# Causal convolution of the recurrence stage moved from VectorE taps to four shifted matrix products, and high and low parts of two ReLU stages taken from PSUM

## The diff under test

In stage 7 the four taps of the convolution are multiplied into the input weights once (`Wtap`, in `norm_stage`, from a new row of an input tensor), and each half chunk is then four fp32 products of these weights with the normed input, shifted by 0 to 3 columns, added up in PSUM; ScalarE takes a tanh and a scaled copy from there. The input product, its copy, the carried columns and all taps on ScalarE and VectorE are gone. The product `conv` stands in the plan beside `gate`, and the second half's pieces move back by one step in part. In stages 4 and 8 the high part is written by ScalarE's ReLU straight from PSUM for every unit, then the negated bias is added to it (by ScalarE; for every fourth unit of stage 8 by VectorE), and VectorE gets the low part from PSUM in one instruction, max(psum, -bias) less that. GpSimd has no part in the split of these two stages any more, and a PSUM bank is given back when the low part is there, where it was given back after the ReLU.

```diff
+        high, low = Sig(sem("s4_high"), order), Sig(sem("s4_low"), order)
+        q_act = Sig(sem("s4_high_unbiased"), order)
...
-                        e.wait_ge(*relu(back(a, 5)))
+                        e.wait_ge(*low.at(back(a, 5)))
...
-                if step == "up" and not odd(a):
+                if step == "up":
                     e.wait_ge(*up_pe.at(a))
-                    if nth[a] >= 4:
-                        e.wait_ge(*low(back(a, 4)))
-                    act(rb[nth[a] % 4], PS[nth[a] % 5], ACT.Relu, bias=bias1(a[1])).then_inc(*r_act(a))
-                elif step == "parts" and odd(a):
-                    e.wait_ge(*r_dve.at(a))
                     if nth[a] >= 6:
                         e.wait_ge(*dn_pe.at(back(a, 6)))
-                    acopy(hb[nth[a] % 6][0], rb[nth[a] % 4]).then_inc(*c_act(a))
+                    act(hb[nth[a] % 6][0], PS[nth[a] % 5], ACT.Relu, bias=bias1(a[1])).then_inc(*high(a))
+                elif step == "parts":
+                    e.wait_ge(*high.at(a))
+                    e.wait_ge(*wsum.at("nb"))
+                    if nth[a] >= 4:
+                        e.wait_ge(*low.at(back(a, 4)))
+                    act(rb[nth[a] % 4], hb[nth[a] % 6][0].bitcast(F32), ACT.Identity, bias=nbias(a[1])).then_inc(*q_act(a))
...
+            ts(nb1[:, 0:8], w("fb1"), -1.0, None, ALU.mult).then_inc(*wsum("nb a"))
+            ts(nb1[:, 8:12], w("sb1"), -1.0, None, ALU.mult).then_inc(*wsum("nb"))
+            e.wait_ge(*wsum.at("nb"))
...
-                elif step == "up" and odd(a):
-                    e.wait_ge(*up_pe.at(a))
-                    if nth[a] >= 4:
-                        e.wait_ge(*low(back(a, 4)))
-                    ts(rb[nth[a] % 4], PS[nth[a] % 5], bias1(a[1]), 0.0, ALU.add, ALU.max).then_inc(*r_dve(a))
                 elif step == "parts":
-                    h, l = hb[nth[a] % 6]
-                    r = rb[nth[a] % 4]
-                    if not odd(a):
-                        e.wait_ge(*r_act.at(a))
-                        if nth[a] >= 6:
-                            e.wait_ge(*dn_pe.at(back(a, 6)))
-                        copy(h, r).then_inc(*c_dve(a))
-                    if not third(a):
-                        e.wait_ge(*high(a))
-                        minus(l, r, h).then_inc(*s_dve(a))
+                    e.wait_ge(*q_act.at(a))
+                    if nth[a] >= 6:
+                        e.wait_ge(*dn_pe.at(back(a, 6)))
+                    stt(hb[nth[a] % 6][1], PS[nth[a] % 5], nbias(a[1]), rb[nth[a] % 4], ALU.max, ALU.subtract).then_inc(*low(a))
...
-                            o = back(a, 5)
-                            e.wait_ge(*(mo_rdve if odd(o) else mo_ract).at(o))
+                            e.wait_ge(*low(back(a, 5)))
...
+                elif step == "up":
                     e.wait_ge(*mo_up.at(a))
+                    if nth[a] >= NH:
+                        e.wait_ge(*mo_down.at(back(a, NH)))
+                    act(hb[nth[a] % NH][0], ups[nth[a] % 5], ACT.Relu, bias=B1[:, unit(a)]).then_inc(*mo_high(a))
...
+                elif step == "parts" and a[3] < 3:
+                    e.wait_ge(*mo_high.at(a))
+                    e.wait_ge(*mo_nb.at("nb"))
                     if nth[a] >= 4:
                         e.wait_ge(*low(back(a, 4)))
-                    act(rb[nth[a] % 4], ups[nth[a] % 5], ACT.Relu, bias=B1[:, n:n + 1]).then_inc(*mo_ract(a))
-                elif step == "parts" and (k == 6 or odd(a)):
-                    e.wait_ge(*mo_rdve.at(a))
-                    if nth[a] >= NH:
-                        e.wait_ge(*mo_down.at(back(a, NH)))
-                    acopy(hb[nth[a] % NH][0], fb[nth[a] % 3] if k == 6 else rb[nth[a] % 4]).then_inc(*mo_hact(a))
+                    act(rb[nth[a] % 4], hb[nth[a] % NH][0].bitcast(F32), ACT.Identity, bias=nB1[:, unit(a)]).then_inc(*mo_qact(a))
...
+            if k == 8:
+                ts(nB1, B1, -1.0, None, ALU.mult).then_inc(*mo_nb("nb"))
+                e.wait_ge(*mo_nb.at("nb"))
...
+                elif step == "parts" and k == 8:
+                    if a[3] == 3:
+                        e.wait_ge(*mo_high.at(a))
+                        if nth[a] >= 4:
+                            e.wait_ge(*low(back(a, 4)))
+                        ts(rb[nth[a] % 4], hb[nth[a] % NH][0].bitcast(F32), nB1[:, unit(a)], None, ALU.add).then_inc(*mo_qdve(a))
+                    e.wait_ge(*(mo_qdve if a[3] == 3 else mo_qact).at(a))
+                    if nth[a] >= NH:
+                        e.wait_ge(*mo_down.at(back(a, NH)))
+                    stt(hb[nth[a] % NH][1], ups[nth[a] % 5], nB1[:, unit(a)], rb[nth[a] % 4], ALU.max, ALU.subtract).then_inc(*mo_ldve(a))
...
+            tt(g3(Wtap, 4), g3(Wtap, 4), w("inT").unsqueeze(1).to_broadcast([128, 4, 256]), ALU.mult).then_inc(*taps_ready("taps"))
+
+        def sync(e):
+            e.wait_ge(s_fence, 4 * begun)
+            nc.sync.dma_start(Wtap, vecs_d[2:3, :].partition_broadcast(128)).then_inc(s_conv, 16)
+        return dict(pe=pe, dve=dve, act=scalar, sync=sync)
...
         def prepare(i):
             yield [("open", (i, 0))]
-            yield [("gate", (i, 0))]
-            yield [("last", (i, 0)), ("open", (i, 1))]
-            yield [("shut", (i, 0)), ("gate", (i, 1))]
-            yield [("last", (i, 1))]
+            yield [("gate", (i, 0)), ("conv", (i, 0))]
+            yield [("conv_out", (i, 0))]
+            yield [("shut", (i, 0)), ("open", (i, 1))]
+            yield [("gate", (i, 1)), ("conv", (i, 1))]
+            yield [("conv_out", (i, 1))]
...
+                takers.append(("skip", a))
-        let_go = {"skip": gt_dve, "in": in_act, "rank": rk_dve, "bc": bc_dve, "delta": ab_act, "output": res_dve}
+        let_go = {"skip": gt_dve, "conv": ev_act, "rank": rk_dve, "bc": bc_dve, "delta": ab_act, "output": res_dve}
...
                     i, x = a
                     bank_free(e, "skip", a)
                     mm(bank("skip", a), tile(skT, x), ch(XK, i)).then_inc(*sk_pe(a))
-                    bank_free(e, "in", a)
-                    mm(bank("in", a), tile(inT, x), ch(XK, i)).then_inc(*in_pe(a))
+                elif step == "conv":
+                    i, x = a
+                    bank_free(e, "conv", a)
+                    for back in range(4):
+                        o = 512 * i - back
+                        wt = Wtap[:, (3 - back) * 256 + 128 * x:(3 - back) * 256 + 128 * x + 128]
+                        if i % 2:
+                            r = mm(pr, wt, XK[:, o:o + 512], back == 0, back == 3)
+                        else:
+                            r = mm(pr[:, back:512], wt, XK[:, 512 * i:o + 512], back == 0, back == 3)
+                    r.then_inc(*cv_pe(a))
...
                 if step == "open":
                     i, x = a
                     sk = ch(sets[i % 2][0], x)
-                    cx = carx[:, 3 * x:3 * x + 3]
                     e.wait_ge(*sk_pe.at(a))
                     set_free(e, i)
                     act(sk, bank("skip", a), ACT.Tanh, scale=0.5).then_inc(*sk_act(a))
-                    if i:
-                        e.wait_ge(*t3_dve.at((i - 1, x)))
-                        e.wait_ge(*cx_act.at((i - 1, x)))
-                    acopy(xe[x][:, 0:3], zero if i % 2 == 0 else cx).then_inc(*xe_act(a))
-                    e.wait_ge(*in_pe.at(a))
-                    acopy(xe[x][:, 3:515], bank("in", a)).then_inc(*in_act(a))
-                    e.wait_ge(*in_act.at(a))
-                    acopy(cx, xe[x][:, 512:515]).then_inc(*cx_act(a))
+                elif step == "conv_out":
+                    i, x = a
+                    e.wait_ge(*cv_pe.at(a))
+                    set_free(e, i)
+                    act(ch(sets[i % 2][1], x), pr, ACT.Tanh, scale=0.5, bias=cb[:, x:x + 1]).then_inc(*xt_act(a))
                     if i:
                         e.wait_ge(*dl_dve.at(i - 1))
-                    act(ch(ev, x), xe[x][:, 0:512], ACT.Identity, scale=cw[:, 4 * x:4 * x + 1], bias=cb[:, x:x + 1]).then_inc(*cv_act(a))
-                elif step == "last":
-                    i, x = a
-                    e.wait_ge(*t3_dve.at(a))
-                    act(ch(sets[i % 2][1], x), ch(ev, x), ACT.Tanh).then_inc(*xt_act(a))
+                    act(ch(ev, x), pr, ACT.Identity, scale=0.5, bias=cb[:, x:x + 1]).then_inc(*ev_act(a))
...
-            def tap(a, j):
-                i, x = a
-                v = ch(ev, x)
-                return stt(v, xe[x][:, j:j + 512], cw[:, 4 * x + j:4 * x + j + 1], v, ALU.mult, ALU.add)
...
             for step, a in plan:
                 if step == "gate":
@@ -2329,17 +2323,10 @@
                     sk = ch(sets[i % 2][0], x)
                     e.wait_ge(*sk_act.at(a))
                     stt(sk, sk, 1.0, bank("skip", a), ALU.add, ALU.mult).then_inc(*gt_dve(a))
-                    e.wait_ge(*cv_act.at(a))
-                    tap(a, 1).then_inc(*t1_dve(a))
-                    e.wait_ge(*t1_dve.at(a))
```

(87 more changed lines are left out.)

21 lines of the change are left out of this document (8 added, 13 removed).

## The computation

```python
def _L1_ffn_ref(x, gate_w, w1, b1, w2, b2, sw1, sb1, sw2, sb2):      # stage 4
    ...
    h = jax.nn.relu(jnp.einsum('end,edh->enh', masked, w1) + b1[:, None, :])
    expert_out = jnp.einsum('enh,ehd->end', h, w2) + b2[:, None, :]
    routing_output = expert_out.sum(axis=0)
    shared = jax.nn.relu(xf @ sw1 + sb1) @ sw2 + sb2

def _L3_attn_ref(resid, norm_w, skip_w, in_w, conv_w, ...):           # stage 7
    x = resid * lax.rsqrt(jnp.mean(resid * resid, -1, keepdims=True) + EPS) * norm_w
    skip = x @ skip_w.T
    xe = x @ in_w.T
    xt = xe.transpose(0, 2, 1)
    xc = lax.conv_general_dilated(xt, conv_w, window_strides=(1,), padding=[(D_CONV - 1, 0)],
                                  feature_group_count=conv_w.shape[0])   # D_CONV = 4
    xs = jax.nn.silu((xc + conv_b[None, :, None]).transpose(0, 2, 1))
    delta = jax.nn.softplus(xs @ wd1.T @ wd2.T + wd2_b)
    ...
    def step(h, inp):
        h = jnp.exp(d_l[:, :, None] * A) * h + (d_l * x_l)[:, :, None] * b_l[:, None, :]
        return h, jnp.einsum('ben,bn->be', h, c_l)
    ...
    return resid + ((ys + xs * W_D) * jax.nn.silu(skip)) @ out_w.T

def _L3_ffn_ref(x, Wr, br, W1, b1, W2, b2):                            # stage 8
    ...
    h = jax.nn.relu(jnp.einsum('bth,ehf->betf', x, W1) + b1[None, :, None, :])
    y = jnp.einsum('betf,efh->beth', h, W2) + b2[None, :, None, :]
    return jnp.einsum('bte,beth->bth', gate, y)
```

## The kernel as it stood

| | |
|---|---|
| median of 3 runs | 2961.39 us (2960.09 to 2972.28) |
| the profiled execution's own time | 2971.4 us |
| its span in the trace | 2969.6 us |
| busy, whole span | PE 83%, DVE 73%, ACT 42%, POOL 33% |
| granted TensorE clock, mean | 0.911 |

### One profiled run, no edit

How to read it: one execution, slowest core, us unless ns; L and a number is a source line. 1 busy time by engine, 2 the same in 40 slices (tenths; PEclk the granted TensorE clock), 3 DMA queues, 4 the chain that set the end, 5 groups by cost and what they waited for, 6 DMA issues and landing times.

```text
span 2969.6 us, 34723 instructions
## 1 busy us (share of the span) xinstructions
PE 2466.0 (83%) x12034; PEld 1751.8 (59%) x12034; DVE 2159.7 (73%) x3859; ACT 1261.5 (42%) x2802; POOL 988.2 (33%) x787
## 2 busy tenths in 40 slices
PE   6677778697999999999699995677777775899998
PEld 2554556576888888888567773222222223667676
DVE  6637556897666666665666664788888897799997
ACT  4221232334444444443355554544444443444444
POOL 1000010232222222222045550444444451466664
PEclk8668899898999999999799996888888898999999
DMA  3000000000000000000100000111111120000001
GB/s 164 0 1 1 1 1 1 1 1 15 1 1 1 1 1 1 1 1 1 58 1 1 1 1 15 54 56 51 50 44 56 58 75 1 1 1 1 1 1 29
DMA packets 25136, 55.56 MB, mean 19 GB/s; under 512 B 2544, under 2 KB 6656, under 8 KB 24448
## 3 DMA queue, kind: packets, MB, share of 16 engines
q1 hardware_dynamic: 24928, 53.32, 5.4%
q0 software_dynamic: 32, 0.02, 0.0%
HBM read 50.96 MB, written 2.36 MB: 18 GB/s over the span
## 4 chain that ended last, share of the span: by engine, by line
PE 46%; DVE 27%; issue 13%; POOL 7%; ACT 6%; DMA 0%; DVEq 0%; POOLq 0%; PEldq 0%; PEld 0%; ACTq 0%; SPq 0%
PE ps L190 43%; DVE TMP L206 5%; DVE TMP L2380 5%; PE ps L197 3%; POOL TMPr L210 3%; POOL XT L210 3%; DVE TMP L209 3%; DVE TMPr L206 3%; ACT TMP L201 2%; DVE TMPr L205 2%; POOL TMP L210 2%; DVE XK L206 1%; ACT TMP L202 1%; DVE TMP L207 1%; ACT TMPr L204 1%
## 5 line engine op out<-in xcount | busy, mean ns | idle before, releaser
L190 PE MATMUL ps<-TMPr 128*128 128x512 f32 (+6 forms) x3976 | 1059.5, 412 | 137.5 <-DVE TMP L206 63.4
L190 PEld LDWEIGHTS ps<-TMPr 128*128 128x128 f32 (+4 forms) x3976 | 734.8, 191 | 498.9 <-issue 151.3
L210 POOL TENSOR_TENSOR TMP<-TMP 128x512 f32<-128x512 f32 (+2 forms) x400 | 461.6, 1169 | 961.2 <-ACT TMP L201 443.9
L190 PE MATMUL ps<-TMP 128*128 128x65 f32 (+4 forms) x4320 | 526.3, 289 | 1.2 <-DVE TMP L205 0.5
L190 PEld LDWEIGHTS ps<-TMP 128*128 128x128 f32 (+3 forms) x4320 | 478.9, 191 | 61.7 <-issue 19.9
L201 ACT ACTIVATE TMP<-ps,W 128x256 f32<-128x256 f32 (+2 forms) x560 | 307.5, 590 | 456.6 <-PE ps L190 227.4
L190 PE MATMUL ps<-TMP,W 128*128 128x512 f32 (+5 forms) x720 | 407.7, 691 | 107.4 <-DVE TMP L209 51.4
L206 DVE TENSOR_TENSOR TMP<-ps,TMP 128x512 f32<-128x512 f32 (+1 forms) x514 | 301.0, 611 | 120.3 <-ACT TMP L201 67.3
L190 PEld LDWEIGHTS ps<-TMP,W 128*128 128x128 f32 (+3 forms) x720 | 130.2, 204 | 289.6 <-issue 213.9
L210 POOL TENSOR_TENSOR TMPr<-XK,TMPr 128x512 fp32r<-128x512 f32 (+1 forms) x132 | 194.7, 1477 | 282.4 <-ACT TMPr L204 282.4
L210 POOL TENSOR_TENSOR TMPr<-TMP,TMPr 128x512 fp32r<-128x512 f32 x96 | 126.6, 1320 | 265.2 <-ACT TMPr L204 265.2
(11 more groups left out here) (172 smaller groups left out, 2924.1 us busy)
## 6 DMA issues: line engine op xcount, KB each, us to landing
TMP<-rows SPq DMA_DIRECT2D x128, 256.0 KB, 3.2
W<-wp SPq DMA_DIRECT2D x1, 4124.0 KB, 13.7
W<-wp SPq DMA_DIRECT2D x1, 3072.0 KB, 25.1
W<-wp SPq DMA_DIRECT2D x1, 2136.5 KB, 18.3
XT<-xT SPq DMA_DIRECT2D x4, 512.0 KB, 5.5
out<-XK SPq DMA_DIRECT2D x8, 256.0 KB, 2.3
W<-wp SPq DMA_DIRECT2D x1, 1993.0 KB, 13.8
W<-wp SPq DMA_DIRECT2D x1, 903.0 KB, 9.4
```

The source lines that it names most:

```text
L190: return nc.tensor.matmul(out, lhsT, rhs, start=start, stop=stop, **k)
L210: gtt = lambda o, a, b, op: nc.gpsimd.tensor_tensor(o, a, b, op)
```

## Expected

The prediction took VectorE to pace stage 7's scan and TensorE to be near its bound in stage 8. Gains of 73 us (stage 7), 8 us (stage 8) and 3 us (stage 4) sum to 84 us: 2877 us, between 2845 and 2915 us.

## On the chip

New time over old: 0.9693, so faster.

| | before | after |
|---|---|---|
| median, runs of the comparison | 2966.84 us (2960.09 to 2979.5, 4 runs) | 2877.78 us (2874.14 to 2879.09, 4 runs) |
| ratio, 95% interval | | 0.9693 (0.9655 to 0.9731) |
| span in the trace | 2969.6 us | 2877.1 us |
| busy PE, DVE, ACT, POOL | 83, 73, 42, 33% | 86, 69, 50, 29% |

A forecast was written before the change was run, and what follows sets the result against it.

The forecast's parts named there:

- The wait before the taps: Stage 7 scan: VectorE idles 3.3 us a half chunk before the first tap, 39.5 us for 36 taps.
- 5.5 us for a half chunk: Stage 7: VectorE's taps (2.2 us) and the idle time before them (3.3 us) both go in each of 16 halves.
- the forecast's 88 us: Stage 7: total of taps and waiting taken off VectorE, 5.5 us for each of 16 halves.
- The burst of four products: Stage 7, TensorE: four fp32 products a half, about 4.5 us, mostly hidden since products come about a scan step early.
- the forecast's 1.13 us a product: Stage 7, TensorE: two records make one fp32 product of 1.13 us; three more a half, 54 us in all.
- The danger named for the slower side: Stage 7: slow clock doubles the bursts (2.08 us a product), gain down to 30 us; part of 3036 us, slower 0.02.
- The charge of 14 us for lost lead and new waits: Stage 7: 14 us set against the 88 us for what is not hidden of the added TensorE products.
- Stage 4 was sized wrongly, 3 us: Stage 4: the changed ReLU units were counted as a gain of 3 us.
- Stage 8, forecast at 8 us: Stage 8: gain of 8 us, TensorE near its bound, idle 11.6 of 340 us; ScalarE's added operations below the pace.
- The stall that the forecast named for the slower side: Stages 4 and 8: held banks stall TensorE 0.3 us a unit, about 105 us; part of 3036 us, slower 0.02.
- Stage 7 was forecast at 73 us: Stage 7: gain of about 73 us, from 88 us less 14 us for lead and waits and 1 us for scaling weights.

## Afterwards

### Why the prediction came true in its total, and where its terms were off

**The main cause.** Two thirds of the gain come from stage 7, where VectorE sets the pace of the scan. With the convolution alone changed, the kernel took 2907.51 us, ratio 0.9797 (0.9768 to 0.9827), and the scan went from 604.1 to 536.9 us. From the first scan to the last result VectorE's row of the taps held 31.4 us of work and 46.7 us of idle time, 78.1 us in all, and the change takes both away. The other third comes from stages 4 and 8, where VectorE's work on the ReLU units had kept TensorE waiting: with these stages alone changed the kernel took 2940.84 us, ratio 0.9908 (0.9884 to 0.9933). In the scan VectorE was busy in 551.8 of 612.2 us before, and in 530.5 of 546.7 us after.

**The wait before the taps, forecast at 3.3 us a half chunk, was right, and so was its cause.** The forecast said that the input product had to wait for the gate to free the shared bank, and that VectorE, having done the gate, then stood still for the product, ScalarE's copy and the first tap. In the kernel before, with nothing moved off VectorE, and only the input product put behind the gate and the taps a step later, the idle time before the taps fell from 46.7 to 7.8 us, the scan from 604.1 to 562.6 us, and the kernel took 2931.77 us, ratio 0.9881 (0.9851 to 0.9911). So about 40 of the 67 us of the scan could be had by order alone. The rest is the taps' own work, less what other operations took back.

**The first chunk was counted wrongly.** The forecast counted 5.5 us for a half chunk, 2.2 us of taps and 3.3 us of waiting, and multiplied it by all 16 halves. The two halves of the first chunk are prepared before any scan runs, and there VectorE waits in any case: three taps made way for waits of 6.87 and 5.08 us for ScalarE behind the convolution's products, and the stretch from the start of stage 7 to its first scan went from 60.9 to 60.2 us, with 1.22 us for scaling the weights in it. 14 halves held the 78.1 us; the first two, 11 us of the forecast's 88 us, gave almost nothing.

**The burst of four products was hidden, as forecast, at almost no charge.** Each of the 14 bursts in the loop took 3.6 to 3.7 us, where the forecast had about 4.5 us. In the one at 2008.6 us the granted clock was 1.00; the forecast's 1.13 us a product was the mean over a stretch in which the clock was 0.83 to 0.90. TensorE was busy 443.7 us of the loop before and 449.7 us after: 42 more fp32 products in 14 halves added only 6 us of busy time, while the mean granted clock in this stretch rose from 0.87 to 0.93. The unchanged products of the scan took 675 ns a record where they had taken 685 ns. The danger named for the slower side, bursts of twice that length, stayed away in the loop: before, the product that took 2.08 us ran at a granted clock of 0.50, after TensorE had been idle for 6.36 us in front of the gate, and this wait is gone. The first burst of all, before the scan, did run in part at 0.50 and took 5.48 us. The new waits of VectorE in the loop are small (1.5 us before the multiplications, where there were none).

**The charge of 14 us for lost lead and new waits had a wrong reason.** In the loop 78.1 us went away and 65.5 us were gained. Of the 12.6 us between, 10.1 us are work that VectorE's other operations gained, and 2.5 us are idle time. The largest part is one row: VectorE's 30 operations with two SBUF operands took 958 instead of 686 ns, 8.1 us in all, and they did so because GpSimd was longer at work beside them.

It goes in two steps. The two conv rows of 515 columns had stood in front of the scan's buffers, and without them those buffers moved, and GpSimd's multiplications took 1269 instead of 1092 ns. VectorE's 30 operations touch none of the moved buffers, but 16 of them now ran into a multiplication of GpSimd that was not yet done, and each ended 0.55 us after it, up to 1.76 us long. The other 14 took 0.68 to 0.69 us. With 1030 unused columns put back in the changed kernel GpSimd took 1089 ns, one VectorE operation ran into it, and the row took 694 ns each. This kernel took 2864.16 us in a single run, 13.6 us under the changed kernel's median, and the scan 527.8 instead of 537.1 us; these 9.3 us are the part that the trace places here. That is 76.3 us under the kernel before, and so nearly all of the 78.1 us. Two further traces agree: with 6 unused columns the scan took 530.0 us, and with the convolution alone changed, without unused columns, 536.9 us.

The Trainium skill's page "GPSIMD Engine Reference", section Specifications, says that GpSimd shares its SBUF interfaces with VectorE, and that there is contention with VectorE instructions that have two SBUF inputs. This case agrees: of VectorE's operations with two SBUF operands the 16 that ran into GpSimd grew longer, to between 0.79 and 1.76 us, and VectorE's multiplications with one operand in PSUM stayed (670 and 673 ns) though most of them ran beside GpSimd.

**Stage 4 was sized wrongly, 3 us for 18.5 us.** The forecast read no row of stage 4; it put 3 us beside the 8 us of stage 8, as if TensorE were as near its bound in both. It was not: in a stretch of 100 us TensorE was busy 91.34 us in stage 4 and 96.12 us in stage 8, and in the whole of stage 4 144.8 of 160.0 us. After the change it was busy 139.3 of 141.5 us. So 13.0 of the 18.5 us are idle time of TensorE that went away, and the other 5.5 us are busy time of its 600 products. Nor is the pace at the bound the same. Stage 8 reached 199 products in 50 us, 251 ns each, with a gate product of 496 ns for each chunk of an expert among them; stage 4 has no such product and reached 222 in 50 us, 225 ns each, from 391 in 100 us, 256 ns each. How much of this difference the gate product makes was not measured. VectorE was busy in 148.6 of 160.0 us of stage 4 before, and in 105.3 of 141.5 us after. In the kernel before, with only the rounded copies of half the units moved from VectorE to ScalarE, stage 4 took 150.1 us and TensorE's idle time in it fell from 15.2 to 8.9 us. So this one operation, by its load on VectorE and its place in the split, carried 10 of the 18.5 us. How the other 8.6 us split between fewer VectorE cycles, the end of the waits for GpSimd and the shorter chain through PSUM is open.

**Stage 8, forecast at 8 us, gave 11.8 us by the reasoning of the forecast.** TensorE's idle time before its main group fell from 11.6 to 5.6 us in 340 us; ScalarE's two operations a unit, 689 and 712 ns, stayed below the pace of about 1.6 us. The stall that the forecast named for the slower side, banks held until the low part is there, stayed small: all of TensorE's waits for the low part came to these 5.6 us. With stages 4 and 8 alone changed the kernel took 2940.84 us, ratio 0.9908 (0.9884 to 0.9933).

**The total** was forecast at 2877 us and measured at 2877.78 us. This closeness is luck in part, since errors cancel. Stage 7 was forecast at 73 us and gave 66 us, stages 4 and 8 at 11 us and gave 30 us, and stretches that the change doesn't touch came out 4 us longer on balance: 84 us forecast, 92.5 us between the traces and 89 us between the medians. The forecast took its 84 us off a median of 2961 us, and the runs of the comparison had a median of 2966.84 us for the kernel before, so the missing 5 us do not show in the total. The unchanged stretch around stage 5 alone differs by 5.4 us between the two traces, as much as some of the terms.

### What to carry to other kernels

Where an engine with the pace shows one wait in each round, ask first whether the order of the plan makes it: a shared bank given back by the very instruction behind which the next one must start costs its whole chain, and here a step's distance in the plan took most of it away without moving any work. Count a gain only in the rounds where the relieved engine is the one waited for; in the first round, with nothing to overlap, the new engine's time stands in the open. And when a change drops a buffer, compare the durations of unchanged operations in both traces, since what lies behind it has moved. Where a VectorE operation grew that touches none of the moved buffers, look in the timeline for the GpSimd operation that it ran into, before you blame its own operands.

### What the runs showed of the hardware

The duration of GpSimd's multiplications depended on where the buffers lay. Shifting the row, scan and product buffers by 24 bytes a partition brought the 255 multiplications of 128x512 in the scan from 1269 to 1090 ns; 4120 bytes did the same (1089 ns). Both shifts leave the buffers 8 bytes off a 16 byte boundary relative to the input sets, and the two differ by 4096 bytes, so no run tells which unit counts, nor which of the operands.

VectorE's operations with two SBUF operands did not get through while a GpSimd multiplication was at work. In the changed kernel 16 of 30 ran into one, and each ended 0.55 us after it, whether it had started 0.25 or 1.21 us before that end. Alone the same operation takes 0.68 to 0.69 us. The subtractions of two SBUF operands in stage 4 show the same: with the rounded copies moved to ScalarE 31 of 72 started while GpSimd was at an operation of its own, and each ended 0.55 us after it.

VectorE's multiplications with one operand in PSUM were free of this: 670 ns before, 673 ns after, 256 of them in the scan, most of them beside GpSimd.
